# The post chain of an attention slot reordered, with matmuls of zeros in the prologue

## The edit

All of it moves work or adds matmuls whose results nobody reads.

- TensorE, each slot: the second half of times V stands before the next scores; the y transposes (light step 0) go behind the first half of key_major; the att transpose goes before its second half; the projection goes right behind that second half, ahead of light step 2 and the first half of the next times V. h01 and h23 move one step later.
- The transposed maxima move from post_ps to a bank of s1_ps. So the first next scores wait for max_x (maxt_ready), and the maxima's transpose no longer waits for the residual.
- VectorE, each slot: residual and statistics go ahead of max_x, y3 ahead of the statistics, and y_n goes to the start of the next slot, behind light steps 3 and 4.
- ScalarE: the first exponential goes ahead of light step 0, copy_att before the third; e_k goes to the end of the slot before.
- x is loaded and added to out_bias in pairs of batches, one pair for each iteration, and the fold of the output bias goes behind job 0's max_x.
- TensorE, prologue: 7 + 28 + 4 + 7 = 46 matmuls of 128x128 zeros by 512 columns (bfloat16) into s2_ps[0]. GpSimd sets zeros_b first.

```diff
-        ("yc1", TAIL, 1, 0), ("h01", TAIL, 1, 1), ("h23", TAIL, 1, 2), ("ff", TAIL, 1, 4),
+        ("yc1", TAIL, 1, 0), ("h01", TAIL, 1, 2), ("h23", TAIL, 1, 3), ("ff", TAIL, 1, 4),
...
-        nmt_ps = post_ps[:, 2, 0:S // 2].bitcast(BF16)
+        nmt_ps = s1_ps[1][:, 0:S // 2].bitcast(BF16)
...
+            def load_x(g):
+                sp.dma_start(x_all[:, bass.ds(g * G, G), :], x[bass.ds(g * G, G)].rearrange("b p d -> p b d")).then_inc(
+                    M[f"x_loaded{g % 2}"], 16)
...
-                sp.dma_start(x_all[:], x.rearrange("b p d -> p b d")).then_inc(M["xall_in"], 16)
+                load_x(0)
...
+                if on(i + 1, SELF) and i + 1 > SELF:
+                    wait_reuse(sp, M["r0_ready"], i)
+                    settle()
+                    load_x(i + 1)
...
+            def keep_busy(n):
+                for _ in range(n):
+                    nc.tensor.matmul(s2_ps[0][:, :], zeros_b[:], zeros_b[:].unsqueeze(1).to_broadcast([P, RH, S]),
+                                     start=True, stop=True, skip_group_check=True)
+            pe.wait_ge(M["blank_set"], 1)
+            keep_busy(7)
...
+                    wait_reuse(pe, M["maxt_ready"], job)
...
-                wait_reuse(pe, M["xpost_ready"], job - 2)
...
+                        keep_busy(28)
+                    if prev:
+                        times_v(i, *prev, 1)
                     if nxt:
                         query_major(*nxt, 0)
-                    if prev:
-                        times_v(i, *prev, 1)
-                    light_work(i, k, 0)
                     if cur:
                         key_major(*cur, 0)
+                    light_work(i, k, 0)
                     if prev:
                         post_transpose_pv(*prev)
                     light_work(i, k, 1)
+                    if static(i) and i == NEXT and k == 3:
+                        keep_busy(4)
                     if nxt:
                         query_major(*nxt, 1)
+                    if static(i) and i == NEXT and k == 3:
+                        keep_busy(7)
+                    if prev:
+                        post_transpose_att(*prev)
                     if cur:
                         key_major(*cur, 1)
                     if prev:
-                        post_transpose_att(*prev)
+                        post_project(*prev)
                     light_work(i, k, 2)
                     if cur:
                         times_v(i, *cur, 0)
-                    if prev:
-                        post_project(*prev)
...
-                if (k, u) == (1, 0) and on(i, TAIL):
+                if (k, u) == (0, 4) and on(i, TAIL):
                     act.wait_ge(M["cn_loaded"], 16 * (i - TAIL + 1))
...
+                    if cur:
+                        exp_bank(*cur, 0, 0)
                     light_work(i, k, 0)
                     if cur:
-                        exp_bank(*cur, 0, 0)
                         exp_bank(*cur, 0, 1)
...
+                    if prev_y:
+                        standardise(*prev_y)
                     if nxt:
                         max_bank(*nxt, 0, 0)
...
+                    if prev:
+                        residual(*prev)
                     light_work(i, k, 2)
+                    if prev:
+                        statistics(*prev)
                     if nxt:
                         widen_max(*nxt)
-                    if prev:
-                        residual(*prev)
-                        statistics(*prev)
                     light_work(i, k, 3)
-                    if prev:
-                        standardise(*prev)
                     light_work(i, k, 4)
+                if static(i) and i == NEXT:
+                    fold_out_bias()
```

More of the change, by code:

```diff
@@ L830, in residual @@
                     dve.wait_ge(M["res_ready"], job - 3)
+                else:
+                    dve.wait_ge(M["r0_ready"], g + 1)
                 nc.vector.tensor_tensor(x_post[:, b, :].unsqueeze(1), post_ps[:, 3, :].unsqueeze(1),
@@ L970, in _ @@
             pool.wait_ge(M["rows_in"], 16)
-            pool.wait_ge(M["xall_in"], 16)
             def row(r, n):
@@ L1020, in iteration @@
                     cur, nxt, prev, prev_y = schedule(i, k)
+                    if k == 0 and on(i, SELF):
+                        first_residual(i - SELF)
                     if k == 0 and on(i, LAST):
```

22 lines of the change are left out of this document (11 added, 11 removed).

## The program it belongs to

```
x = tgt + mha(tgt, tgt, tgt, mask);  x = layernorm(x, g1, be1)
x = x + mha(x, memory, memory);      x = layernorm(x, g2, be2)
x = x + relu(x @ w1 + b1) @ w2 + b2; x = layernorm(x, g3, be3)
Q_phi = elu(x); K_phi = elu(ctx); KV = K_phi^T ctx
Z = 1 / (Q_phi . sum(K_phi) + 1e-6)
out = layernorm(x + (Q_phi @ KV) * Z, gamma, beta)
```

## Baseline

| | us |
|---|---|
| median of 3 runs | 375.33 (369.15 to 375.81) |
| the profiled execution | 371.56 |
| its span | 369.2 |

### Its profile

How to read it: one execution, slowest core, us unless ns; L and a number is a source line. 1 busy time by engine, 2 the same in 40 slices (tenths; PEclk the granted TensorE clock), 3 DMA queues, 4 the chain that set the end, 5 groups by cost and what they waited for, 6 DMA issues and landing times.

```text
span 369.2 us, 7803 instructions
## 1 busy us (share of the span) xinstructions
PE 275.2 (75%) x2804; PEld 168.5 (46%) x2804; DVE 191.0 (52%) x601; ACT 152.0 (41%) x370; POOL 114.5 (31%) x218
## 2 busy tenths in 40 slices
PE   4118669688798879787978797889887974866550
PEld 3003334354474447444645474546544642644440
DVE  5075355546556646565557656755674524353121
ACT  2003414445464355444554555465434551352220
POOL 4031110111123342325141624342334236123424
PEclk9657967989896989798978998999698966585565
DMA  2570101201210011001200120011000001000000
GB/s 89 167 214 2 57 18 53 60 10 34 58 38 20 25 53 58 17 20 51 64 20 14 52 70 19 20 37 56 19 28 25 2 4 38 14 10 0 14 0 14
DMA packets 26973, 14.43 MB, mean 39 GB/s; under 512 B 7912, under 2 KB 26040, under 8 KB 26936
## 3 DMA queue, kind: packets, MB, share of 16 engines
q1 hardware_dynamic: 25928, 13.55, 12.8%
q10 hardware_dynamic: 1008, 0.40, 0.4%
HBM read 5.33 MB, written 1.05 MB: 17 GB/s over the span
## 4 chain that ended last, share of the span: by engine, by line
PE 63%; DVE 15%; POOL 9%; issue 6%; ACT 2%; DMA 2%; SPq 2%; POOLq 0%; DVEq 0%; ACTq 0%
PE proj_ps L466 10%; PE av_ps L436 8%; PE s_ps L408 6%; PE s_ps L418 5%; PE proj_ps L500 5%; PE s_ps L402 4%; PE s_ps L383 4%; PE s_ps L375 4%; PE post_ps L456 4%; POOL rstd L988 3%; PE post_ps L447 3%; PE proj_ps L516 3%; PE post_ps L452 2%; PE proj_ps L479 2%; DVE y_n L846 2%
## 5 line engine op out<-in xcount | busy, mean ns | idle before, releaser
L630 ACT ACTIVATE probs<-s_ps 128x512 f32<-128x512 f32 (+1 forms) x128 | 72.7, 596 | 72.8 <-PE s_ps L418 71.8
L791 DVE TENSOR_REDUCE neg_max<-s_ps 128x4 f32<-128x512 f32 (+1 forms) x128 | 68.3, 575 | 22.6 <-PE s_ps L383 22.6
L986 POOL TENSOR_SCALAR var_e<-mv 128x1 f32<-128x1 f32 x32 | 7.4, 230 | 162.2 <-DVE mv L840 162.2
L516 PE MATMUL proj_ps<-id_f,y_n 128*128 128x128 f32 x32 | 11.8, 368 | 33.2 <-DVE y_n L846 30.0
L807 DVE TENSOR_TENSOR max_x<-post_ps,max_is_j 128x256 bf16<-128x256 bf16 x32 | 13.6, 424 | 42.9 <-PE post_ps L393 42.9
L375 PE MATMUL s_ps<-bias_q,id_b 128*128 128x512 bf16 x64 | 24.5, 473 | 12.0 <-DMA sq_wide<-sq_lo 6.2
L636 ACT COPY av_sb<-av_ps 128x256 f32<-128x256 f32 x32 | 11.9, 371 | 51.0 <-PE av_ps L436 50.9
L466 PE MATMUL proj_ps<-x_t,w_sb 128*128 128x256 f32 x80 | 29.8, 504 | 1.2 <-issue 1.2
L418 PE MATMUL s_ps<-max_x,unit_sel 64*128 64x256 bf16 (+1 forms) x256 | 29.1, 312 | 0.0
L846 DVE TENSOR_SCALAR y_n<-x_post,mv,rstd 128x128 f32<-128x128 f32 x32 | 11.1, 346 | 29.4 <-POOL rstd L988 29.4
L652 ACT ACTIVATE x_t<-proj_ps,col_sb 128x128 f32<-128x128 f32 x32 | 14.6, 457 | 28.2 <-PE proj_ps L516 28.2
(11 more groups left out here) (107 smaller groups left out, 526.8 us busy)
## 6 DMA issues: line engine op xcount, KB each, us to landing
xt_in<-in_x_t SPq DMA_DIRECT2D x8, 128.0 KB, 2.3
sq_wide<-sq_hi SPq DMA_DIRECT2D x32, 32.0 KB, 1.9
sq_wide<-sq_lo SPq DMA_DIRECT2D x32, 32.0 KB, 1.9
cq_wide<-cq_hi SPq DMA_DIRECT2D x32, 32.0 KB, 1.9
cq_wide<-cq_lo SPq DMA_DIRECT2D x32, 32.0 KB, 1.9
out<-o_all SPq DMA_DIRECT2D x8, 128.0 KB, 1.9
sk_rows<-sk_hi SPq DMA_DIRECT2D x14, 64.0 KB, 1.9
sk_rows<-sk_lo SPq DMA_DIRECT2D x14, 64.0 KB, 1.9
```

The lines of the kernel that those rows point to most:

```text
L516: nc.tensor.transpose(bank[:, 0:S], y_n[:, int(name[2]), :], id_f[:]).then_inc(full(name), 1)
L630: nc.scalar.activation(probs[0:n, h, r, :, :, :].rearrange("p u j n -> p (u j n)"), s2_ps[r][0:n, :], ACT.Exp, scale=SCALE).then_inc(M["ex ...
L791: nc.vector.tensor_reduce(neg_max[:, b, r, RH * h:RH * (h + 1)], scores, AX_X, ALU.max, negate=True).then_inc(M["max_done"], 1)
```

## On the chip

Run time went down by 13.4%.

The changed kernel takes 321.67 us (median of 4 runs, 318.4 to 325.63), the kernel before 373.35 us beside it (369.15 to 375.81). The ratio is 0.866, with a 95% interval of 0.852 to 0.880. The forecast was 327.

What follows compares the result with a forecast made beforehand. TensorE, fullest but unsaturated, was held by waits for VectorE's normalised rows and half-speed clock after stalls. Steady 31.3, prologue 7.9, start-up 2.5 and tail 2.0 sum to 43.7 us off 369.2: 325.5, plus 2.4 is 327.9, forecast 327, range 308 to 346.

Steps and rivals of the forecast that it cites:

- The y_n and y3 stalls: TensorE's waits for VectorE's normalised rows: y_n from 30 us to under 8, y3 from 14 to under 5.
- A steady iteration: Four slots between 60 and 308 us: 36.9 us falls to 32.2, gaining 31.3 us over 6.7 iterations.
- The work at full clock: TensorE's busy time in a steady iteration at full clock, taken as 29.1 us against a mean of 31.7.
- The waits beside e_k's: New steady waits: max_x 0.4 twice, att 0.45, exponentials 0.2, unlisted semaphore steps 0.45 us per iteration.
- e_k's wait: Slot 1: ScalarE's e_k waits for the ctx_n transfer, delaying the av copy TensorE needs, 1.2 us per iteration.
- The step that failed: Steady part: no new stall is as long as 1.34 us, which left the clock at 1.00, so full clock stays.
- half speed stays: Rival: TensorE's clock falls as often, an iteration keeps 2.6 us more, 17 us slower, 344 us; chance 0.12.
- Prologue: Up to TensorE's next job: it starts near 21 us, behind w_rest, instead of 28.87, gaining 7.9 us.
- Zeros: The 46 prologue matmuls of zeros: taken as zero gain, bounds 3 us lost to 1.5 gained.
- Start-up and tail: Earlier projection in the start-up gains 2.5 us; linear-attention arithmetic during GpSimd's root in the tail gains 2.
- GpSimd against VectorE: Eight addition pieces of 0.56 us may each hold up VectorE: at worst 4.5 us, taken as nothing.
- The rival on the slower side: max_x 2 us late per slot gives 8.2 us of waits an iteration and 380 us; chance 0.03.

Runs made afterwards that it cites:

- one move alone: Kernel before with only the y transposes moved behind the first half of the keyed scores on TensorE: 358.14 us, ratio 0.966.
- the first profile: Changed kernel, unaltered, profiled in the longest of its four executions: 325.63 us, span 323.8.
- the kernel without the e_k stall: Changed kernel with SyncE issuing the next group's ctx_n load ahead of the eight cq pieces: 312.56 us, ratio 0.839.
- the second profile: Changed kernel run again unaltered, another execution with span 315.6 us; that run's median 320.85 us, ratio 0.857.
- The part alone: Kernel before with only x loaded and added in pairs and the bias fold behind job 0's max_x: 365.81 us, ratio 0.987.

## Afterwards

### Why the prediction was right, point by point

**The sum.** Forecast 43.7 us off the span of 369.2, found 45.4 in one profile and 53.6 in another; forecast 327, found 321.7. The likeliest case, 320 to 335, came in, at its lower end. The terms came out as follows.

**The y_n and y3 stalls** were expected to go from the steady part: under 8 us, found 6.5, with 2.7 of it in one tail wait; and under 5, found 2.6. Making one move alone, and taking the projection's move back, show that TensorE's order matters from both sides (13 us alone, 16 us lost), but in part through other things than y_n's wait: the clock in the first, the wait for max_x in the second. The moves on VectorE, which took y3's wait away, and the maxima's bank were not tried by themselves.

**A steady iteration** was forecast at 32.2 us; 33.0 was found in the first profile and 31.9 in the second. In the forecast, busy time falls by 2.6 us an iteration and idle time by 2.1; found were 2.1 and 1.8 in the first profile and 2.7 and 2.3 in the second. So the balance of clock and cover was right too. But the 32.2 is in part luck, a sum of terms that erred in opposite ways. *The work at full clock* was put at 29.1; it is 28.4 (141.90 / 5 in the kernel without the e_k stall). The prediction's own working, 29.7 less 0.9 to 1.7, gives 28.0 to 28.8; the 29.1 lies outside it. *The waits beside e_k's* were put at 1.9 of the 3.1, and are 1.9 (30.2 less 28.4), though in other places: max_x, put at 0.4 twice (its bank, and VectorE's order), does not appear in the steady part, while the first scores' wait for neg_max and the kv products' wait for VectorE (L526), about 0.45 an iteration each, were not named; att, put at 0.45 with 0.2 more for the exponentials, has 0.3. The rest is idle time in pieces too small for the list. *e_k's wait* was foreseen at its place, with its releaser and whom it holds up, at 1.2 us per iteration. By the medians it cost 8.3 us, which over 6.7 iterations is 1.2 too, but by the two pairs of profiles 1.7 and 2.7 per iteration (159.70 and 164.92 less 151.19, over five).

**The step that failed** is the sentence that none of the new stalls is as long as 1.34 us and that the clock therefore stays full. It failed twice. The pv stall was sized as an average, 1.2 in every iteration; it came as 1.89, 1.71, 1.43 and 2.29 us in four and as nothing in the fifth. And 1.34 us is no bound: in the second profile a stall of 1.33 was followed by half speed. Nor do longer ones always bring it, and the trace of before already had this: the iteration near full clock that the prediction leans on (209.84 to 244.59) begins right behind a stall of 1.86 us, with the clock at 1.00. How much of the clock's loss stayed thus differed from execution to execution, which the prediction could not size from one trace. The clock was 0.96 in the steady part of the first profile and 0.98 in that of the second, not 1.00. The forecast that it would be 1.00 in nearly all stretches holds for 20 of the 23 stretches of 8 us between 60 and 244 (0.96 or more) and fails in three, which stand at 0.57, 0.82 and 0.83. The rival "half speed stays" was thus right for a stretch in three of the five iterations, and in two of five in the second profile.

**Prologue**: forecast 7.9, found 6.8; the scores came at 22.07 and the next keyed ones at 23.5, in the window of 22 to 24, and behind w_rest as foretold. The transfer came 1 us later than the estimate near 21. In the second profile they came at 21.14, 7.7 gained. The part alone gave 6.1 at this point and some 5 over the run.

**Zeros**: taken as 0, and no effect found by taking them out or by adding them alone. The reason given, that the gain at the scores ends in the wait for w_rest, is what the kernel without them shows.

**Start-up and tail**: forecast 4.5 beside the steady part. The steady term covered 6.7 iterations, and by the five that are cleanly comparable (3.9 each) it brought 26 in the first profile, not 31.3, and by the second (4.9 each) 33. The stretches around them gained more than was forecast: all four behind the first scores together 38.6 us in the first profile, against 35.8. The start-up's 6.7 us are all idle time (14.6 before, 7.3 after). The nearly whole iteration behind the steady ones gained mostly by the clock, 25.82 us of work at 0.76 before against 19.58 at 0.96:

```profile
280.40:314.91 34.51, 25.82 (x247) 16.50 (x247) 15.15 (x57) 15.37 (x38) 13.14 (x26) 0.76 0.05 15
```

In the rest, 3.6 of the 5.2 us are idle time. Before, it had a 3.55 us wait for y_n; waits of 2.74 for y_n, 1.86 for y3 and 2.01 for the linear attention are left.

**GpSimd against VectorE**: taken as 0. nm_parts, which took 4.43 us beside GpSimd's addition of 4.49, takes 0.18 once that addition comes later. The Trainium skill, "SBUF — State Buffer", section "Who interferes with whom", calls the shared port pair an exclusive lock; the fall from 4.43 to 0.18 agrees with it. The eight pieces took 0.72 to 0.73 us each, not the forecast 0.56, so the worst case was 5.8 us and not 4.5. What they cost was not measured by itself; the steady iterations at clock 1.00 leave no more than 1.9 us each for all waits together.

**The rival on the slower side**, max_x late in every slot, did not come about, and the projection's return shows the condition: with it late, max_x is waited for 15 times by 0.9 us, and the run is 16 us longer, still well under the kernel before.

### What to carry to other kernels

When an engine waits for a chain that leaves and returns to it, count the items in its queue between the two ends, and move ready ones there. The reordering of the slots as a whole gave what the prologue (about 5) and the zeros (0) leave of 52 us; of its parts one move of TensorE gave 13 alone and another was worth 16. Then look at which transfer became the latest, and at its place in the issuing queue; moving one DMA issue ahead of eight others was worth 8.3 us, more than the rearrangement of the compute around it could give (3.7, inside the spread, and 0 for the att transpose). Do not count on a length of stall below which the clock is safe because one such stall left it alone: here 1.34 us did and 1.33 us, in another execution, did not. Read several instances, and more than one execution.

### What the hardware showed beyond this

- Seven matmuls of zeros ahead of the first projections did not quicken them: 2.07 us for L484 x4 with them, 2.08 before. They ran at 0.45 us each, the 28 behind those projections at 0.22. The granted clock's column gives 1.00 for the whole prologue, so in its first microseconds the durations and not the column show the speed.
- In the tail six zeros (2.77 us) behind a half-idle stretch did not bring the clock back; the work behind them stayed at half speed for at least 3.75 us more.
- Waits of up to 0.5 us left the clock at 1.00 over 151 us at a stretch, and with waits of 0.9 us for max_x twice an iteration it stood at 0.99 over 190 us. Of stalls between 1.33 and 1.86 us some were followed by 8 us at 0.57 or 0.79 and some by 8 us at 1.00, in the same program and at the same place.
